# Routing of a mixture of experts in another order: counts by matrix products, shorter VectorE passes, one shared FFN group spread over three bodies

**Trace summary.** How to read it: one execution, slowest core, us unless ns; L and a number is a source line. 1 busy time by engine, 2 the same in 40 slices (tenths; PEclk the granted TensorE clock), 3 DMA queues, 4 the chain that set the end, 5 groups by cost and what they waited for, 6 DMA issues and landing times. The chain is left out here.

```text
span 387.5 us, 7680 instructions
## 1 busy us (share of the span) xinstructions
PE 319.2 (82%) x2259; PEld 288.5 (74%) x2259; DVE 280.8 (72%) x853; ACT 200.5 (52%) x472; POOL 238.6 (62%) x218
## 2 busy tenths in 40 slices
PE   0587888675857999999999999999999987899650
PEld 0476886564756988988899888999888976789550
DVE  0076789999975686777777777776777676844976
ACT  1266477676344655556466655665566554542300
POOL 5785847524136677877877788878877876550000
PEclk9999999895589999999999999999999999999985
DMA  5499857860465789999999999999899999659997
GB/s 170 146 320 329 266 196 221 296 225 20 131 185 164 185 210 261 243 239 235 230 237 253 243 226 221 245 260 231 224 252 231 240 226 236 121 51 349 349 366 243
DMA packets 63784, 87.93 MB, mean 227 GB/s; under 512 B 9632, under 2 KB 47232, under 8 KB 63744
## 3 DMA queue, kind: packets, MB, share of 16 engines
q1 hardware_dynamic: 50432, 66.45, 54.7%
q0 software_dynamic: 13312, 21.00, 27.6%
HBM read 60.95 MB, written 26.48 MB: 226 GB/s over the span
## 5 line engine op out<-in xcount | busy, mean ns | idle before, releaser
L516 POOL DMA_INDIRECT acc_dram<-front,wi x64 | 106.5, 1664 | 37.1 <-ACT front L679 12.3
L500 POOL DMA_INDIRECT back<-rows_dram,ri x56 | 63.6, 1135 | 17.5 <-issue 10.2
L917 DVE TENSOR_TENSOR ylo<-w,yhi 128x352 fp32r<-128x352 f32 x128 | 66.1, 517 | 3.7 <-ACT yhi L651 3.5
L1251 PE MATMUL bank<-w,front 88*128 88x256 f32 x256 | 65.8, 379 | 0.6 <-DVE front L983 0.6
L1137 PE MATMUL bank<-yhi,sw13hi 128*128 128x256 f32 (+1 forms) x192 | 56.5, 294 | 5.2 <-DVE hf L829 5.1
L1137 PE MATMUL bank<-yhi,sw13lo 128*128 128x256 f32 (+1 forms) x192 | 55.3, 288 | 0.0
L1137 PE MATMUL bank<-ylo,sw13hi 128*128 128x256 f32 (+1 forms) x192 | 55.1, 287 | 0.0
L1233 PE MATMUL bank<-yhi 128*128 128x352 f32 x128 | 50.0, 391 | 3.6 <-DVE ylo L917 3.6
L651 ACT CAST yhi<-w 128x704 fp32r<-128x704 f32 x64 | 50.6, 792 | 0.0
L1251 PEld LDWEIGHTS bank<-w,front 88*128 88x128 f32 x256 | 45.0, 189 | 4.3 <-issue 0.8
L679 ACT COPY front<-bank 128x256 f32<-128x256 f32 x64 | 23.8, 372 | 43.2 <-PE bank L1251 42.1
(11 more groups left out here) (116 smaller groups left out, 735.7 us busy)
## 6 DMA issues: line engine op xcount, KB each, us to landing
w<-w_t SPq DMA_DIRECT2D x64, 352.0 KB, 4.2
w<-w_t SPq DMA_DIRECT2D x64, 176.0 KB
acc_dram<-zeros SPq DMA_DIRECT2D x15, 512.0 KB, 6.8
x_all<-x SPq DMA_DIRECT2D x8, 512.0 KB, 6.1
rows_dram<-front SPq DMA_DIRECT2D x8, 512.0 KB, 3.8
out<-x_all SPq DMA_DIRECT2D x8, 512.0 KB, 6.0
back<-acc_dram SPq DMA_DIRECT2D x6, 512.0 KB, 6.4
y_all<-acc_dram SPq DMA_DIRECT2D x6, 512.0 KB, 8.4
```

The source lines that it names most:

```text
L500: pool.indirect_dma_start(xe[:, slot, :], None, rows_dram, bass.IndirectOffsetOnAxis(index, 0), bounds_check=N - 1, oob_is_err=False).then ...
L516: pool.indirect_dma_start(acc_dram[a], bass.IndirectOffsetOnAxis(wi[:, slot, 0:1], 0), ey[:, slot, :], None, bounds_check=N + CAP - 1, oob ...
L917: nc.vector.tensor_tensor(w13lo[slot % 2][:, k, :], w13[:, slot, k, :], w13hi[slot % 2].bitcast(F32)[:, k, :], ALU.subtract).then_inc(s["w ...
L1251: last = mm(ey_ps, ehT[0:IH, slot % 2, k, :], w2[:, slot, k, :], start=(k == 0), stop=(k == 1))
```

**Starting point.**

| measure | before |
|---|---|
| median of 3 timed runs | 392.74 us (391.83 to 394.47) |
| profiled execution | 389.39 us, span 387.5 us |
| mean granted TensorE clock | 0.954 |
| busy PE / DVE / ACT / POOL | 319.2 / 280.8 / 200.5 / 238.6 us |
| DVE busy from 30 to 110 us | 71.12 of 80 us |
| DMA | 87.93 MB, mean 227 GB/s |

**Task.**

```python
# x: (128, 32, 256); subject, bias: per batch entry; weights: (8, 32, 32)
y = einsum('bct,bcd->bdt', x, weights[subject]) + bias[subject][:, :, None]
xf = y.reshape(4096, 256)                       # 4096 tokens
scores = softmax(xf @ gate_w.T)                 # 64 experts
gate_vals, idx = top_k(scores, 6)
# position of each choice in its expert's list: count of earlier choices of that expert
pos = cumsum(onehot(idx.reshape(-1)))[...] - 1
keep = pos < 128                                # capacity of an expert
buf[expert, pos] = token                        # 64 lists of 128 tokens
xe = xpad[buf]
ye = (silu(xe @ w1.T) * (xe @ w3.T)) @ w2.T     # per expert, inner size 176
routed = sum over the 6 choices of keep * gate_val * ye[expert, pos]
shared = silu(xf @ sw1.T) * (xf @ sw3.T) @ sw2.T   # inner size 352
return x + (routed + shared)
```

**Modification.** The counts of earlier groups are no longer added on GpSimd: each group's counts come from four products with a matrix of ones into further columns of the same PSUM bank, and VectorE adds them to a running `base`, which is also what the slots start from. Counts are in steps of 1/32, so that expert and place come apart with fewer passes. The keys (logits less their maximum, with a floor) take four passes of 64 columns, one for each tile, in place of two passes over all four tiles; the mark of the chosen compares with a constant; the slots take one pass and a 64-wide add in place of two passes; one-hots of four tiles are one instruction, except in the last groups. Shared group 0 runs in the second, third and fourth body, two or three pieces in each, and its low halves of h are made on VectorE in place of GpSimd. Exponentials come one body later. The zero fill of the sums starts two groups later, and the last of it and the first experts' weights are queued ahead of the last store of the scores. Gathers and scatters read their indices in place, without a copy per expert. The expert loop is written as one stretch of 48 experts with four groups in place of two of 24 with two, which gives the same order. In the core of the diff below, lines that it takes out of the bodies' order are left out.

```diff
-LB = 24
-PER_LB = 2
+LB = 48
+PER_LB = 4
...
-        cnt_ps = bank[6][:, 0:E]
+        cnt_ps = bank[6][:, GT * E:GT * E + E]
...
+        ROUTED = {1: dict(a=(0, 0), b=(0, 1), e=(0, 2)),
+                  2: dict(a=(0, 3), b=(0, 4), e=(0, 5)),
+                  3: dict(b=(0, 6), c=(0, 7))}
...
         @block.sync
...
             for g in range(NG):
                 if g + 2 < NG:
                     sp.wait_ge(x_in[g % 2], (g // 2 + 1) * 16)
                     load_group(g + 2)
-                for a in range(2):
-                    if a == 1 or g in LATE:
-                        sp.dma_start(acc_tiles[a][:, g * GT:(g + 1) * GT, :],
-                                     zeros[:, :].unsqueeze(1).to_broadcast([P, GT, D])).then_inc(s["sums_started"], 16)
+                if g > 1:
+                    clear_sums(g - 2)
...
                 if g % 2 == 1 and g > 1:
                     store_scores(g // 2 - 1)
-                    if g > 3 and g // 2 - 2 < EARLY:
-                        start_sum(g // 2 - 2)
-            store_scores(NB - 1)
...
+            start_sum(0)
+            for g in range(NG - 2, NG):
+                clear_sums(g)
             for slot in range(SLOTS):
                 load_w13(slot, slot)
                 load_w2(slot, slot)
+            store_scores(NB - 1)
...
         @block.gpsimd
...
+            left_of_y(0, slot_of(0))
+            gather_weights(3)
+            for b in range(1, NB):
+                if b * 2 + 2 < NG:
+                    gather_weights(b * 2 + 2)
+                scores_of(b - 1)
+                if b * 2 + 3 < NG:
+                    gather_weights(b * 2 + 3)
+                if b <= EARLY:
                     left_of_y(b, slot_of(b))
-                if ahead < NG:
-                    gather_weights(ahead)
-                if shared:
-                    left_of_h(b - 1, 3)
-                    left_of_h(b - 1, 4)
-                    left_of_h(b - 1, 5)
-                carry_of(b * 2)
-            left_of_y(EARLY, slot_of(EARLY))
-            carry_of(NG - 1)
             scores_of(NB - 1)
...
-                wait_apart(pool, s["ri_done"], e - XS + 1, s["pool_passed"])
-                gather_rows(slot, ri[:, slot, 0:1])
+                gather_rows(slot, idx_read[:, e:e + 1])
...
         @block.scalar
...
+                silu_at(b - 1, "f")
+                take_rows(first, 0, b)
+                round_at(b - 1, "f")
+                silu_at(b, "a")
+                take_yT(first)
                 if b == 0:
+                    round_y(0, slot_of(0))
...
+                round_at(b, "a")
                 if b > 0:
-                    pay(b * 2 - 2, 0)
+                    exp_of(b - 1)
+                take_rows(second, 1, b)
+                if b > 1:
+                    pay(first - 3, 1)
...
+            exp_of(NB - 1)
             for r in range(NG - 3, NG):
                 pay(r, r % 2)
...
         @block.vector
...
-                nc.vector.tensor_tensor(k64, lg_ps, rowmax[:, :].unsqueeze(2).to_broadcast([P, GT, E]),
-                                        ALU.subtract).then_inc(s["shift_done"], 1)
-                dve.wait_ge(s["shift_done"], g + 1)
-                nc.vector.tensor_scalar(k64, k64, FLOOR, None, ALU.max).then_inc(s["key_done"], 1)
+                for q in range(GT):
+                    last = nc.vector.tensor_scalar(k64[:, q, :], lg_ps[:, q, :], rowmax[:, q:q + 1], FLOOR, ALU.subtract, ALU.max)
...
-                nc.vector.tensor_tensor(mine, left[:, :, 0:E], key[:, par, :, 0:E], ALU.is_lt).then_inc(s["chosen_done"], 1)
+                nc.vector.tensor_scalar(mine, left[:, :, 0:E], GONE / 2, None, ALU.is_lt).then_inc(s["chosen_done"], 1)
...
+                begin = slot0 if r == 0 else base
+                nc.vector.tensor_tensor(slotv[:, :, :], pos_ps, begin[:, :].unsqueeze(1).to_broadcast([P, GT, E]),
+                                        ALU.add).then_inc(s["slotv_done"], 1)
+                dve.wait_ge(s["slotv_done"], r + 1)
+                nc.vector.tensor_tensor(base[:, :], cnt_ps, begin[:, :], ALU.add).then_inc(s["base_done"], 1)
...
+                nc.vector.tensor_tensor(pos_h[:, :, :, :], twice, exp_h[:, :, :, :], ALU.subtract).then_inc(s["code_done"], 1)
...
+            def one_hot(out, columns, code, width, tiles):
...
+                shape = [P, tiles * TOPK, width // 2, 2]
+                return nc.vector.tensor_tensor(out.rearrange("p q k (c w) -> p (q k) c w", w=2),
                                                columns.rearrange("p (c w) -> p c w", w=2).unsqueeze(1).to_broadcast(shape),
...
+                gated_at(b - 1, "f")
+                choose(second - 2, 1)
+                settle_at(b - 1, "f")
+                if b > 1:
                     one_hot_pos(first - 3, 1)
+                gated_at(b, "a")
+                slots_of(first - 2)
+                codes_of(first - 2)
+                settle_at(b, "a")
+                one_hot_exp(first - 2, 0)
+                sums_of(b - 1)
+                one_hot_pos(first - 2, 0)
+                gated_at(b, "b")
                 shifted_logits(first, 0, b)
+                settle_at(b, "b")
+                gated_at(b, "c")
+                slots_of(second - 2)
+                settle_at(b, "c")
+                codes_of(second - 2)
+                gated_at(b, "d")
+                one_hot_exp(second - 2, 1)
+                settle_at(b, "d")
                 choose(first, 0)
+                gated_at(b, "e")
                 shifted_logits(second, 1, b)
+                settle_at(b, "e")
...
-            def read_index(e, slot, rounds):
-
-                wait(dve, xe_in[slot], rounds * 16)
-                nc.vector.tensor_copy(ri[:, slot, :], idx_read[:, bass.ds(e, 1)]).then_inc(s["ri_done"], 1)
-
-            def write_index(e, slot):
-
-                wait(dve, acc_added[slot % 2], landed(e, slot))
-                nc.vector.tensor_copy(wi[:, slot, :], idx_write[:, bass.ds(e, 1)]).then_inc(s["wi_done"], 1)
...
+            def empties():
+
+                dve.wait_ge(s["base_done"], NG)
+                nc.vector.tensor_tensor(empty[:, :], base[:, :], slot0[:, :], ALU.subtract).then_inc(s["count_read"], 1)
+                dve.wait_ge(s["count_read"], 1)
+                nc.vector.tensor_scalar(empty[:, :], empty[:, :], step_p[:, 0:1], dump_p[:, 0:1], ALU.is_le, ALU.mult).then_inc(s["empty_done"], 1)
...
             choose(NG - 1, 1)
-            one_hot_exp(NG - 3, 1)
-            one_hot_pos(NG - 3, 1)
+            one_hot_pos(NG - 3, 1, tiles=1)
...
         @block.tensor
...
-                pe.wait_ge(s["carry_done"], r + 1)
-
-                if isinstance(r, int) and r == NG - 1:
-                    pe.wait_ge(s["slotv_done"], r)
-                else:
-                    wait(pe, s["shift_done"], r + 2)
+                pe.wait_ge(s["chosen_done"], r + 1)
+                wait(pe, s["base_done"], r)
+                wait(pe, s["key_done"], min(r + 2, NG))
                 grp = chosen[:, bass.ds(r * GT, GT), :]
                 mm(pos_ps, earlier[:, :], grp, start=True, stop=False)
                 mm(pos_ps, mark[:, :], grp, start=False, stop=False)
                 for q in range(GT - 1):
-                    mm(pos_ps[:, q + 1:GT, :], ones[:, :], chosen[:, bass.ds(r * GT + q, 1), :].to_broadcast([P, GT - 1 - q, E]),
-                       start=False, stop=False)
-                mm(pos_ps, ones[:, :], carry[:, bass.ds(r, 1), :].to_broadcast([P, GT, E]), start=False, stop=True).then_inc(s["pos_done"], 1)
+                    last = mm(pos_ps[:, q + 1:GT, :], ones[:, :], chosen[:, bass.ds(r * GT + q, 1), :].to_broadcast([P, GT - 1 - q, E]),
+                       start=False, stop=(q == GT - 2))
+                for q in range(GT):
+                    last = mm(cnt_ps, ones[:, :], chosen[:, r * GT + q, :], start=(q == 0), stop=(q == GT - 1))
+                last.then_inc(s["pos_done"], 1)
...
+                rows(first, 0, b, added)
+                piece_at("a")
                 if b == 0:
                     pe.wait_ge(s["consts"], 1)
                 turn_rows(first, 0)
                 if b == 0:
                     logits(first, 0)
+                if b == 1:
+                    pe.wait_ge(s["one_hot_const"], 1)
+                if b > 0:
+                    positions(first - 2, 0)
+                rows(second, 1, b, added)
                 if b > 0:
                     logits(first, 0)
+                piece_at("b")
+                if b > 1:
                     table_of(first - 3, 1)
+                piece_at("c")
+                turn_rows(second, 1)
                 if b > 0:
                     positions(second - 2, 1)
+                piece_at("d")
                 logits(second, 1)
+                piece_at("e")
                 if b > 0:
                     table_of(first - 2, 0)
+                piece_at("f")
...
```

(163 more changed lines are left out.)

133 lines of the change are left out of this document (35 added, 98 removed).

**Estimate beforehand.** VectorE was taken to bound the routing, TensorE the stretch from 200 to 320 us. Net 7 us on VectorE's path, 1 us for carry chain and rest, 1 us in the expert part: 9 us, giving 383.5 us, range 375 to 391.

**After the run.** The kernel now needs 1.4% less time.

The changed kernel takes 386.68 us (median of 4 runs, 384.09 to 391.23); the kernel before takes 392.28 us (median of 4 runs, 390.73 to 394.47). The ratio is 0.986, interval 0.981 to 0.991: 1.4% or 5.6 us faster. All ratios here leave disturbed runs out, so they can differ from the quotient of the medians. The profiled execution took 384.09 us, span 382.3.

What follows compares the result with a forecast made beforehand.

Steps and rivals of the forecast that it cites:

- the carry chain: Routing: carry chain on GpSimd and one expert-code one-hot go, three more TensorE products a group fit its slack; 1 us credited.
- the expert part: Expert loop: index copies go, with 9.2 us of VectorE's time and 24 us of waits; TensorE idles 3%, so 1 us.
- the term that carried the sum: Routing, about 20 to 118 us: VectorE sets the pace, so its shorter work saves net 7 us on the path.
- Keys: VectorE's routing: passes of 0.929 and about 0.424 us become four 64-wide PSUM reads at 0.224 us; 3.6 us less.
- merged one-hots: VectorE's routing: merging four one-hots saves 0.4 us in each of eleven merged ones, 4.4 us.
- net 7 us less on the path: VectorE's routing: keys 3.6, slots 1.6 and one-hots 4.4 us saved, 2.5 us added for low halves of h.
- a cost of 2.5 us: VectorE's routing: six low halves of h come over from GpSimd at about 0.42 us each, 2.5 us added.
- The rival: Engines wait in turns on the PSUM bank shared by logits, positions and counts: 398 us; chance 0.09 of over 1% slower.
- Weights and zero fill ahead of the last scores: 4 MB queued ahead of the last scores' store, some 12 us, hold up first gathers: 398 us; slower chance 0.09.

**Why the prediction was right.**

The forecast was 383.5 us, 375 to 391, from a sum of 9 us: 7 us less work on VectorE's path in the routing, 1 us for the carry chain and the rest of the routing, 1 us in the expert part. The kernel came to 386.68 us: the direction and the range held, and 5.6 of the 9 us came. Part of that is luck: the term that carried the sum gave nothing by itself, and what let it through stood in the sum as a cost.

- **The main cause.** VectorE's shorter passes in the routing (keys, marks of the chosen, codes, merged one-hots) together with the six low halves of h moved from GpSimd to VectorE are enough for a gain of this size. In the old order, with nothing else of the change, these two took the kernel from 392.5 to 387.06 us (ratio 0.986, 0.981 to 0.992). The passes without the move gave nothing that shows (391.59 us, 0.9985, 0.993 to 1.004). The move without the passes was not run, so how much it brings alone stays open; in the profile before, VectorE never waits for a low half of h, and TensorE once, for 1.3 us.
- **What the rest of the change did.** The indices read in place are the second part: worth 0.4% alone in the kernel before (391.61 us, 0.992 to 0.9997), and by middle values 0.8% in the changed kernel, where the copies put back gave 393.06 us (0.994, 0.990 to 0.998, in place of 0.986). The rest of the new routing seems to give about 0.8% back: that kernel at 0.994 has the same passes, the same move and the same index copies as the one in the old order at 0.986. In the changed kernel the passes show less, too: with the two long key passes and the one-hots of single tiles put back it took 390.16 us (0.992, 0.986 to 0.997). These intervals overlap, so the shares within the change are not settled.
- **The sizes of the passes came out, one of them for another reason.** Keys were to lose 3.6 us of VectorE's time and lost 3.9 (two groups of 3.4 and 7.4 us became one of 6.9); merged one-hots were to lose 4.4 and lost 4.2 (26.8 to 22.6 us); from 30 to 110 us VectorE is busy 65.6 in place of 71.1 us. The sum took 0.929 us for the length of the second key pass. That is a mean of five passes of 0.29 us and three of 2.76, 1.74 and 1.46 us beside GpSimd; undisturbed, the two old passes take 0.74 us from the first start to the last end, and the four new ones 0.86. The keys' gain is the drawn-out passes that are gone. The 3.4 us are this row of the kernel before:

```profile
L752 DVE TENSOR_TENSOR key<-bank,rowmax 128x256 f32<-128x256 f32 x8 | 3.4, 425 | 0.3
```

- **The step that failed: "net 7 us less on the path".** It took VectorE, busy 71 of 80 us, for what sets the pace throughout. Where the shared group runs, GpSimd paced it too: with shorter passes alone VectorE stood 3.2 us for a low half of h, which GpSimd makes behind four weight gathers of about 1.3 us each. So the move of the low halves, booked as a cost of 2.5 us, is what let the saving through; in the trace of the passes with the move the indices came 6.3 us sooner than before. In the changed kernel's own profile they came 2.2 us sooner, and in a second profile of the same routing 3.9 us later than before.
- **The new order of the bodies was taken as neutral.** What in it gives part of the gain back stays open. Packing the shared group again changed nothing (386.09 us); putting the keys ahead of the gates gave no gain (390.94 us). TensorE waits for the fourth group's weight rows, 1.9 us in the changed kernel's profile and 4.4 to 6.2 us in four others with that order, against 0.2 us before; but with a fourth buffer for those rows, which takes this wait away, the time was no lower (387.15 us).
- **The expert part was undersized.** 1 us was credited for the index copies, on the argument that TensorE idles only 3% there. The stretch from expert 8 to 55 takes 162.1 to 162.9 us in the six kernels without the copies and 164.5 to 166.8 us in the four with them. All 64 experts took 3.9 us less in the changed kernel, and 2.1 us less with the copies alone taken away. But the scatters, each waiting for an earlier one to land, then end later behind the last expert (the last one starts 5.6 in place of 3.0 us behind the last copy). What came through with the copies alone gone was 0.42% (0.03 to 0.81), 1.6 us.
- **The rival.** The loss was to come if the engines wait in turns on the PSUM bank that logits, positions and counts share. TensorE's waits for that bank to be read out were 7.3 us before, from 20 to 112 us, and 7.1 us in the changed kernel's profile: they did not grow. Weights and zero fill ahead of the last scores held nothing up: GpSimd's first gather waits 9.9 us for the indices, and that wait ends last.

**What to carry to other kernels.**

An engine that is 90% busy does not always set the pace: before pricing its savings, ask for each pass what it will wait for when it comes earlier, and look at what stands ahead of that in the other engine's queue. Small passes on the critical chain do not belong behind a batch of indirect DMA issues on GpSimd. And a loop that gets shorter has to be followed to its last store: what drains behind it may take the gain. A change of many parts can hide one that costs: here the parts that pay were found by putting them alone into the old kernel.

**What the runs showed of the hardware.**

VectorE and GpSimd held each other up. In the kernel before, the second key pass takes 0.29 us in five of eight groups, but 2.76 us where it meets a GpSimd subtract; VectorE's and GpSimd's timelines:

```profile
22.00 2.76 DVE L755 TENSOR_SCALAR key<-key 128x256 f32<-128x256 f32 x1
...
30.61 0.29 DVE L755 TENSOR_SCALAR key<-key 128x256 f32<-128x256 f32 x1
...
22.10 2.50 POOL L462 TENSOR_TENSOR ylo<-y_all,yhi 128x512 fp32r<-128x512 f32 x2
```

After the change the scores' product on GpSimd takes 2.46 us beside merged one-hots, in place of 1.04 to 1.06 us before:

```profile
35.92 1.72 DVE L791 TENSOR_TENSOR back<-iota_c,pos_h 128x3072 f16<-128x3072 f16 x1
...
36.09 2.46 POOL L444 TENSOR_TENSOR scores<-exps,rsum 128x512 f32<-128x512 f32 x1
```

The new key passes, which read PSUM, took 0.86 us for four in all eight groups; one of these stood beside the same GpSimd subtract, which ran from 22.10 to 24.61 us:

```profile
22.16 0.86 DVE L740 TENSOR_SCALAR key<-bank,rowmax 128x64 f32<-128x64 f32 x4
```

The Trainium skill, page SBUF — State Buffer, section "SBUF: two separate sides", says that the two engines share one pair of ports as an exclusive lock, held for a whole instruction, when VectorE runs in a two-port mode or reads two inputs from SBUF. These lines agree: each drawn-out instruction ends behind the end of the other engine's (24.76 behind 24.60 us, 38.55 behind 37.64 us).

TensorE's granted clock fell after a stretch with idle time. From 40 to 45 us of the changed kernel it is busy 2.65 of 5 us, and in the next 5 us its granted clock is 0.50, the lower level of 1.2 GHz; the kernel before, busy 5.00 and 3.68 us in these two stretches, keeps 1.00.

```profile
40.00:45.00 5.00, 2.65 (x23) 2.33 (x22) 4.23 (x14) 4.12 (x9) 4.32 (x5) 0.89 0.97 228
45.00:50.00 5.00, 5.00 (x41) 4.91 (x41) 4.44 (x17) 0.48 (x2) 4.23 (x4) 0.50 0.73 255
```
